# Sums over key rows by four 128x32 column tiles, in two batches a unit, with the features reordered

### Which function is being tuned?

```python
q, k, v = silu(x @ Wq.T), silu(x @ Wk.T), silu(x @ Wv.T)      # (32, 256, 16 heads, 8)
f = log_sigmoid(x @ Wf.T)                                      # one decay per head
k = k / max(norm(k), 1e-12)
# per head, over the 256 positions:
S = exp(f) * S + k[:, None] * v[None, :]                       # 8 x 8 state
o = einsum('bhk,bhkv->bhv', q, S)                              # sum over the key rows
o = o * sigmoid(x @ Wg1.T @ Wg2.T)
o = (o - mean(o)) / sqrt(var(o) + 1e-5) * ln_w
attn = o @ Wo.T
```

### Which lines change?

The selection matrices shrink from 128 to 32 columns, each sum goes to its own 32 partitions of the bank, and four of them are issued together. The products come in two batches: v = 0 to 3 in TensorE's step 5, v = 4 to 7 in step 1 of the next unit. The gating, the turn of the outputs, their product with Wo, their statistics and the turn of the norms stand one or two steps later. The columns of Wg2 and the rows of Wo and ln_w are permuted on the host to the new feature order.

```diff
-        collect = sb("collect", [P, HD, P])
+        collect = sb("collect", [P, HD, P // COLS])
...
-                    if v == 1 and not first:
+                    if v == 2 and not first:
                         gate_o(u - 1, 1 - par)
...
-                    if v == 4 and not first:
+                    if v == 5 and not first:
                         statistics_o(u - 1, 1 - par)
-                    if v == 5 and not first:
+                    if v == 6 and not first:
                         means_o(u - 1, 1 - par)
...
-            def collect_v(u, par, v):
-                if v in POOL_V:
-                    pe.wait_ge(qs_pool, len(POOL_V) * u + POOL_V.index(v) + 1)
-                else:
-                    pe.wait_ge(qs_dve, len(DVE_V) * u + DVE_V.index(v) + 1)
-                if v == 0:
+            def collect_four(u, par, r):
+
+                for j in range(COLS):
+                    v = COLS * r + j
+                    if v in POOL_V:
+                        pe.wait_ge(qs_pool, len(POOL_V) * u + POOL_V.index(v) + 1)
+                    else:
+                        pe.wait_ge(qs_dve, len(DVE_V) * u + DVE_V.index(v) + 1)
+                if r == 0:
                     wait(pe, o_ready, u - 1)
-                pe.matmul(o_ps[par], collect[:, v], q_state[:, v], start=(v == 0), stop=(v == HD - 1)
-                          ).then_inc(collected, 1)
+                n = P // COLS
+                for j in range(COLS):
+                    v = COLS * r + j
+                    pe.matmul(o_ps[par][n * j:n * j + n, :], collect[:, v], q_state[:, v],
+                              start=(r == 0), stop=(r == 1)).then_inc(collected, 1)
...
-                    if v > 0:
-                        collect_v(u, par, v - 1)
-                    elif not first:
-                        collect_v(u - 1, 1 - par, HD - 1)
-                    if v == 2 and not first:
+                    if v == 1 and not first:
+                        collect_four(u - 1, 1 - par, 1)
+                    if v == 5:
+                        collect_four(u, par, 0)
+                    if v == 3 and not first:
                         turn_outputs(u - 1, 1 - par)
-                    if v == 3 and not first:
+                    if v == 4 and not first:
                         output_product(u - 1, 1 - par)
                     if not last:
                         if v < 2:
                             project(u + 1, v)
-                        if v == 4:
+                        if v == 6:
                             turn_norms(u + 1, 1 - par)
```

More of the change, by code:

```diff
@@ L58 @@
 POOL_V = (0, 2, 4, 6)
+COLS = 4
 DVE_V = tuple(v for v in range(HD) if v not in POOL_V)
@@ L1386, in _ @@
             units_in_steps(pe, step)
-            collect_v(UNITS - 1, 1, HD - 1)
+            collect_four(UNITS - 1, 1, 1)
             turn_outputs(UNITS - 1, 1)
@@ L1411 @@
     spread = np.stack([(row == (col // HD) * HD + v) for v in range(HD)], axis=1).astype(f32)
-    collect = np.stack([(row // HD == col // HD) & (col % HD == v) for v in range(HD)], axis=1).astype(f32) * f32(0.5)
+    part = np.arange(P // COLS)[None, :]
+    collect = np.stack([(part // H == v // COLS) & (part % H == row // HD) for v in range(HD)], axis=1
+                       ).astype(f32) * f32(0.5)
+    spot = np.arange(D)
+    order = (spot % H) * HD + spot % (P // COLS) // H * COLS + spot // (P // COLS)
     token = row + P * np.arange(TILES)[None, :] - T // 2
@@ L1417 @@
         wg1=a["Wg1"],
-        wg2t=a["Wg2"].T,
-        wot=a["Wo"].T,
-        ln_w=a["ln_w"].reshape(D, 1),
+        wg2t=a["Wg2"].T[:, order],
+        wot=a["Wo"].T[order],
+        ln_w=a["ln_w"].reshape(D, 1)[order],
         gate_b=np.broadcast_to(a["bg"].reshape(1, 1, E), (P, UT, E)),
```

### What does the profiler show before the change?

How to read it: one execution, slowest core, us unless ns; L and a number is a source line. 1 busy time by engine, 2 the same in 40 slices (tenths; PEclk the granted TensorE clock), 3 DMA queues, 4 the chain that set the end, 5 groups by cost and what they waited for, 6 DMA issues and landing times.

```text
span 902.7 us, 17575 instructions
## 1 busy us (share of the span) xinstructions
PE 755.1 (84%) x4476; PEld 613.8 (68%) x4477; DVE 714.7 (79%) x1556; ACT 394.0 (44%) x871; POOL 538.0 (60%) x577
## 2 busy tenths in 40 slices
PE   4789995999999999999999877776788667766664
PEld 2568985999999999999999644443444434443332
DVE  7888993656566656655655699999999999999996
ACT  3444123445454545545454414344444444444422
POOL 2223984444444444344434288888877888878886
PEclk9675556999999999999999999999888998999997
DMA  6851001232333223223212200111111111111112
GB/s 174 243 170 43 1 0 58 58 68 73 55 90 69 65 58 90 84 46 92 59 47 83 57 26 21 47 47 48 47 38 35 38 46 46 46 44 44 46 44 61
DMA packets 72439, 56.63 MB, mean 63 GB/s; under 512 B 8208, under 2 KB 63648, under 8 KB 72416
## 3 DMA queue, kind: packets, MB, share of 16 engines
q1 hardware_dynamic: 63584, 38.27, 14.5%
q0 software_dynamic: 8832, 18.11, 8.7%
HBM read 36.68 MB, written 19.66 MB: 62 GB/s over the span
## 4 chain that ended last, share of the span: by engine, by line
PE 50%; DVE 33%; issue 10%; POOL 2%; DMA 2%; DVEq 1%; SPq 1%; ACT 1%; POOLq 0%; ACTq 0%
DVE state L1071 19%; PE psum L1281 14%; PE psum L1139 9%; PE psum L1140 9%; PE psum L1141 9%; DVE kv L1058 4%; PE psum L1241 3%; PE psum L1200 3%; DVE attn L1046 3%; PE psum L1261 2%; DVE bn_o L1033 1%; POOL y L594 1%; DVE q_state L1079 1%; DVE k_n L1025 1%; DMA x_rows<-in_x 1%
## 5 line engine op out<-in xcount | busy, mean ns | idle before, releaser
L1338 PE MATMUL psum<-q_state,collect 128*128 128x512 f32 x256 | 149.3, 668 | 92.6 <-DVE q_state L1079 88.1
L979 DVE SCALAR_TENSOR_TENSOR hidden<-psum,b_s,gated 128x256 f32<-128x256 f32 x288 | 137.5, 481 | 74.3 <-ACT gated L693 73.5
L566 POOL DMA_INDIRECT slot_rows<-xn_dram,tokens_now x148 | 146.1, 987 | 82.6 <-POOL tokens_now L562 58.2
L1071 DVE TENSOR_TENSOR_SCAN state<-decay,kv 128x512 f32<-128x512 f32 x128 | 194.0, 1516 | 0.0
L693 ACT ACTIVATE gated<-psum,b_s 128x256 f32<-128x256 f32 x288 | 136.7, 475 | 123.0 <-PE psum L1141 118.6
L594 POOL DMA_INDIRECT y<-y_dram,slots_now x128 | 160.5, 1254 | 29.4 <-issue 24.7
L1139 PE MATMUL psum<-xs_hi,w_hi 128*128 128x256 f32 x576 | 167.7, 291 | 4.5 <-issue 2.6
L1140 PE MATMUL psum<-xs_lo,w_hi 128*128 128x256 f32 x576 | 164.0, 285 | 0.0
L1141 PE MATMUL psum<-xs_hi,w_lo 128*128 128x256 f32 x576 | 164.0, 285 | 0.0
L1281 PE MATMUL psum<-w_s,hidden 128*128 128x128 f32 x1152 | 140.4, 275 | 0.0
L1281 PEld LDWEIGHTS psum<-w_s,hidden 128*128 128x128 f32 x1152 | 134.3, 192 | 0.0
(11 more groups left out here) (142 smaller groups left out, 1191.2 us busy)
## 6 DMA issues: line engine op xcount, KB each, us to landing
y_dram<-y_rows SPq DMA_DIRECT2D x72, 128.0 KB
w_raw<-in_w SPq DMA_DIRECT2D x20, 256.0 KB, 3.2
x_rows<-in_x SPq DMA_DIRECT2D x16, 256.0 KB, 3.0
xn_dram<-xn_rows SPq DMA_DIRECT2D x16, 256.0 KB, 2.4
x_res<-in_x SPq DMA_DIRECT2D x16, 256.0 KB, 3.6
out_rows<-attn SPq DMA_DIRECT2D x16, 256.0 KB, 2.4
slot_rows<-xn_dram,tokens_now POOLq DMA_INDIRECT x148, 2.6
w_s<-in_w SPq DMA_DIRECT2D x9, 256.0 KB, 2.7
```

The costliest lines, as they stand in the source:

```text
L566: pool.indirect_dma_start(slot_rows[:, h, s], None, xn_dram, bass.IndirectOffsetOnAxis(tokens_now[:, h, s:s + 1], 0)).then_inc(rows_in[h], 16)
L979: dve.scalar_tensor_tensor(out=hidden[:, h, c], in0=h_ps[c], scalar=b0_s[:, bass.ds(HC * e + c, 1)], in1=gated[:, c], op0=add, op1=mul).th ...
L1071: dve.tensor_tensor_scan(state[:, v % 4], decay[:, par], kv[:, v % 2], 0.0, mul, add).then_inc(state_ready, 1)
L1338: pe.matmul(o_ps[par], collect[:, v], q_state[:, v], start=(v == 0), stop=(v == HD - 1)).then_inc(collected, 1)
```

### How long did it take before?

| | |
|---|---|
| time, median of 3 (lowest to highest) | 904.26 us (902.48 to 906.3) |
| span of the profiled execution | 902.7 us |
| TensorE busy, whole span | 755.1 us (84%) |
| VectorE busy, whole span | 714.7 us (79%) |
| the sums (L1338), 128 products in 256 records | 149.3 us busy, 92.6 us idle before them |
| stretch 500 to 880 us: TensorE / VectorE / ScalarE / GpSimd busy | 279.20 / 367.67 / 160.73 / 299.97 us of 380 |
| same stretch, TensorE's granted clock | 0.94 of full speed |
| bytes a second in the second and third 40th of the span | 243 and 170 GB/s |

### What happened to the run time?

The edit cost 4.0% of the run time.

The changed kernel took 940.33 us (median of 4, 939.02 to 942.25), the kernel before 905.0 us on the same chip: a ratio of 1.040 with a 95% interval of 1.038 to 1.042. The change costs 35 us. The profiled execution spans 938.8 us.

A forecast was written before the change was run, and what follows sets the result against it. VectorE was taken to bound the last stage; 904.3 us plus 9 of waiting minus 1.6 for the smaller selection matrix gave about 911 us, range 900 to 918.

The forecast's parts named there:

- VectorE bounds the last stage: Last stage, about 500 to 880 us: VectorE was taken as the bound, 367.67 of 380 us busy, in 16 units.
- The sums run four at a time, and that by itself gives no time: TensorE, last stage: 128 sums filling 149.3 us run four at a time, perhaps 110 us less, none counted in the time.
- the quarter that was counted: TensorE's 128 sums in the last stage, 149.3 us of records, were to shrink to near a quarter.
- TensorE has slack, so none of its lost work enters the time: Last stage: perhaps 110 us less TensorE work, counted as no gain because TensorE has slack there.
- The late gating makes VectorE wait about 0.6 us a unit, 9 us in all: Last stage, product for v = 5: a 3.3 us chain against some 2.7 us of VectorE work, in 15 units.
- The 1.88 us from the projection to the product by keys: Last stage: claimed time from a projection's start to the product by keys after the next spread, part of a 3.3 us chain.
- The change leaves VectorE's operations as they are: Last stage: VectorE's operations were taken as unchanged, with work removed from TensorE alone.
- A smaller selection matrix gives 1.6 us at the start: Load ahead of rows of x: matrix shrinks from 512 to 128 KB; 384 KB at 243 GB/s give back 1.6 us.
- The other side, 898 us: ScalarE's chain closes just in time; VectorE's TensorE waits and part of its GpSimd losses go: 898 us; chance of faster 0.17.

### Why was the prediction wrong?

**Main cause of the outcome.** The kernel is 35 us slower (940.33 us against 905.0) because of where the change puts VectorE's small steps (the gating, the statistics and the means), and not because of the new sums. With the new sums and every step in its old place it took 903.86 us; with the old sums and the new steps, 930.45. Against the 903.86 us the loss has two parts, 36 us together.

The larger part, 22 us, is the order of VectorE's work against GpSimd's. With the gating alone put back the kernel still took 926.01 us, and VectorE hardly waited; instead its operations that read two tiles from SBUF were held while GpSimd's ran, that is, their records last until shortly after GpSimd's end. The means, 0.3 us of work, now stand ahead of the keys' product (k times the inverse norms), so the scan of v = 7 starts 0.43 us ahead of GpSimd's second sum (xy) in place of 0.69, and takes 2.8 us in place of 1.2. The statistics, a step later, put the scan of v = 5 beside GpSimd's query product of v = 4 (1.7 us in place of 1.2). The two late steps together let the scan of v = 6 start 0.77 us ahead of GpSimd's first sum (y) in place of 0.23: it takes 1.2 us in place of 2.6, and the query product of v = 5 behind it is held instead (1.7 in place of 0.7). Together that is 1.7 us a unit. With the gating and the statistics back the kernel took 927.96 us, with the gating and the means back 915.58: the two places don't add up. TensorE's three moved steps (two turns and the output product) were put back in no run by themselves; what the traces show of them is one wait of VectorE for the turn of the norms, 2.4 us in the second unit of that last kernel. That the place does it and not the work was shown directly: 0.3 us of unread aggregation added to the order of before, with the new sums, ahead of the keys' product gave 927.08 us, in VectorE's step 2 it gave 903.75. The Trainium skill, "SBUF — State Buffer", section "Who interferes with whom", states that a VectorE instruction with two SBUF inputs contends with a GpSimd instruction that reads SBUF, and that the port pair the two share is "an exclusive lock". The traces agree: the scan that starts at 741.63 us ends at 744.45, 1.10 us after GpSimd's sum (742.06 to 743.35), so nearly all of its own 1.22 us comes behind that sum; and the product by keys (kv), with one input from PSUM, keeps its 0.7 us beside GpSimd's operations, a mean of 686 ns where it was 676.

The smaller part, 13 to 14 us, is VectorE's wait for the spread product of v = 5, 1.21 us a unit. It needs the late gating and the lower clock together. With the gating back at a clock of 0.74 the wait was gone (926.01 us); with the gating late and TensorE kept busy by unread products, at a clock of 0.87, the wait was nearly gone too (927.66 us). It is worth a little less than 1.21 us a unit: with the gating late, GpSimd's query product beside the scan of v = 3 takes 1.28 us in place of 1.55, and that scan 1.45 in place of 1.70.

**Point by point.**

- *VectorE bounds the last stage.* Right. It was busy for 367.67 of 380 us before, and the whole loss shows in its row of operations, as longer ones and as its wait for one product.
- *The sums run four at a time, and that by itself gives no time.* Right. At the upper clock four take 1.06 us where one took 1.02, and alone they gave 903.86 us against 904.25. All the sums take 48.0 us in place of 149.3, a third and not the quarter that was counted, as the clock was lower: at the lower level four take 1.94 us. The Trainium skill, "TensorE: Matmul & The Clock Gate", section "Why this matters for your kernels", says that products with outputs in separate groups of 32 partitions run side by side; the trace agrees by the 1.06 against the 1.02 us.
- *TensorE has slack, so none of its lost work enters the time.* Half right. With the sums shortened TensorE stood idle for up to 4.6 us at a time and its granted clock in the last stage (500 to 880 us) fell from 0.94 to 0.71; the projection and the spread behind it, on a path that the late gating had just made tight, took 2.54 us where 1.88 were counted and 1.47 are needed at the upper clock.
- *The late gating makes VectorE wait about 0.6 us a unit, 9 us in all.* The chain was right in each link, its size was not, by two errors of opposite sign. The 1.88 us from the projection to the product by keys were taken where the projection's first product stood behind a sum still under way (recorded at 0.79 us; the two behind it took 0.39, at a granted clock of 1.00). Without such a sum ahead and at the upper clock that product takes 0.50 and the whole stretch 1.47, and with the busy TensorE VectorE came to the product by keys only 0.24 us late (0.83 us from start to start where 0.59 is usual). At the lower clock, which the prediction did not count on, it is 1.3 us late. The term of 9 us measured 14; that it came that near is luck, as the two errors partly cancel.
- *The change leaves VectorE's operations as they are.* This is the step that failed. Their number and shapes stay, their durations don't: 1.7 us a unit, 22 us in all with the gating back, for which the sum had no term. The row of the scan with its mean of 1523 ns hid it: single scans took 1.22, 1.43, 1.70 and 2.60 us in the timeline of before, and GpSimd's work beside them tells them apart.
- *A smaller selection matrix gives 1.6 us at the start.* Not settled. The last stage's first keys' product came 1.8 us earlier, at 510.99 us in place of 512.83. But that start scatters by more: in the eight kernels here with the smaller matrix it lies between 509.6 and 513.2 us, in the two with the larger one at 512.8 and 513.0. The kernel with the new sums in the old steps was only 0.4 us faster than before, less than its uncertainty.
- *The other side, 898 us.* It needed VectorE to lose less to GpSimd. The reverse happened; that the two engines hold each other was named there, with the wrong sign.

### What carries over to other kernels?

Where VectorE and GpSimd both run operations with two SBUF inputs, the order of the small steps is part of the kernel's time: before moving one, look at the single durations of the large operations in the timeline, and for each long one at what GpSimd started beside it. Here 0.3 us of added work cost 1.8 us a round at one place (units of 25.7 us in place of 23.9) and nothing at another, and a mean over the group didn't tell. Work taken off TensorE lowered its clock here: in the last stage from 0.94 to 0.80 with the steps in their old places, and to 0.71 with the new ones. The first cost nothing, since no chain through TensorE was tight; the second cost 13 us, once the gating that TensorE's chain waits for came later.

### What did the runs show of the hardware?

Which of the two engines is held isn't read from which record starts first. A scan of the changed kernel, and GpSimd's second sum:

```profile
608.14 3.00 DVE L1072 TENSOR_TENSOR_SCAN state<-decay,kv 128x512 f32<-128x512 f32 x1
...
608.76 1.29 POOL L582 TENSOR_TENSOR xy<-y,x_res 128x512 f32<-128x512 f32 x1
```

The scan starts 0.62 us ahead of the sum and is held. In the kernel with the old steps and the added work in VectorE's step 2, a scan at 721.67 us with the sum at 722.36, 0.69 us behind, keeps its 1.22 us. Over all ten traces, from 520 us on, the turn lies between 0.62 and 0.68 us: every scan that starts less far ahead of a GpSimd sum or product, or after its start, and overlaps it is held and ends 1.08 to 1.10 us after it; every scan that starts further ahead keeps its 1.2 to 1.3 us. The kernel before had its scan of v = 7 at 0.69, less than 0.1 us from the turn. For VectorE's query product the turn lies elsewhere: the changed kernel's at 757.93 us started 0.24 us ahead of GpSimd's at 758.17 and kept its 0.67 us, while GpSimd's took 1.56. Why the two operations differ stays open.

Adding work made a kernel faster: twenty unread products a unit took the changed kernel from 940.33 to 927.66 us, and its granted clock over the whole span from 0.809 to 0.879.
